# Block rows turned by VectorE in 32x128 pieces instead of by TensorE, and pair weights for eight blocks at once

## What was changed

TensorE's `block_x` is gone. VectorE turns the rows by sixteen operations per block, each from 32 rows and 128 values into 32 partitions of bank 2: twelve (row groups 0 to 2) behind the low part of x of the block before, four (row group 3) behind the low part of h. Block 1 has its own place for the turned parts (`RXT1`), so that blocks 0 and 1 are both turned ahead of the loop. The weight columns come by a transfer of their own for eight blocks at once, in three VectorE operations per eight blocks, and the row loads leave these eight values out. The diff, without the declarations:

```diff
@@ -175,6 +175,11 @@
             return [R[0:rows, at + h * size + k * n:at + h * size + (k + 1) * n] for h in range(2)], rows, n
 
         RXT = view(34816, 2, KD, P)
+        RXT1 = view(WSZ, 2, KD, P)
+
+        def rxt(b):
+            return RXT1 if b == 1 else RXT
+
         RHT = view(35840, 2, HC, P)
         xrows = [R[:, 36864 + ROW * s:36864 + ROW * (s + 1)].bitcast(f32) for s in range(4)]
         tcmp = R[:, 36864:36864 + (MAXB + 1) * NE].rearrange("p (b e) -> p b e", e=NE)
@@ -206,6 +211,12 @@
         def stored_through(t):
 
             return 16 * sum(STAGED[i] == STAGED[t] for i in range(t + 1))
+
+        def w_ext(b, n):
+
+            at = 2 * TOPK * (b % (4 * EARLY))
+            pairs = crow[:, at:at + 2 * TOPK * n].rearrange("p (b c) -> p b c", b=n)
+            return pairs[:, :, 0:TOPK], pairs[:, :, TOPK:2 * TOPK]
 
         yring = [scratch[:, D * s:D * (s + 1)] for s in range(4)]
 
@@ -220,7 +231,7 @@
         iota_b = crow[:, 432:432 + MAXB + 1]
         block_e = small[:, 0, HPAD:HPAD + MAXB + 1]
         block_w = small[:, 1, HPAD:HPAD + MAXB]
-        picked = small[:, 1, HPAD + MAXB + 1:HPAD + MAXB + 1 + TOPK]
+        picked = small[:, 1, HPAD + MAXB + 1:HPAD + MAXB + 1 + EARLY * TOPK].rearrange("p (b k) -> p b k", k=TOPK)
         gwt = GWT[:, :, :].rearrange("p k e -> p (k e)")
         iota_e, iota_j, down_e = gwt[:, 0:NE], gwt[:, NE:2 * NE], gwt[:, 2 * NE:3 * NE]
         bstf = bst[:, :, :].rearrange("p t s -> p (t s)")
@@ -581,6 +592,7 @@
                     pool.wait_ge(fw_lo, SHP + PIECES)
                 elif e < NWS:
                     pool.wait_ge(o_mm, SHD)
+                    pool.wait_ge(u3_mm, 2)
                 else:
                     freed = pool.value_load(tab[0:1, MAXB + 1 + e - NWS:MAXB + 2 + e - NWS], min_val=1, max_val=MAXB + 1)
                     pool.wait_ge(blk_done, freed)
@@ -847,6 +859,17 @@
             shared_hi(5)
             shared_hi(6)
 
+            def load_weights(b):
+
+                n = min(EARLY, MAXB - b)
+                if b == 0:
+                    act.wait_ge(sh_st[5], 16 * STAGED.count(5))
+                elif b >= 4 * EARLY:
+                    act.wait_ge(w_ok, 3 * (b // EARLY - 3))
+                at = 2 * TOPK * (b % (4 * EARLY))
+                act.dma_start(crow[:, at:at + 2 * TOPK * n].rearrange("p (b c) -> p b c", b=n),
+                              xs_dram[b * P:(b + n) * P, D:ROW].rearrange("(b p) c -> p b c", p=P)).then_inc(w_ld, 16)
+
             def load_block(b):
                 if b == 0:
                     act.wait_ge(tab_ok, 1)
@@ -860,19 +883,23 @@
                     for k in range(1, TOPK):
                         act.wait_ge(sc_st[k], 16 * TILES + 16)
                 if b >= 4:
-                    act.wait_ge(w_ok, b - 3)
-                    act.wait_ge(xr_ps, b - 3)
+                    act.wait_ge(xr_tr, b - 3)
+                if b < MAXB and b % EARLY == 0 and b:
+                    load_weights(b)
                 if b < MAXB:
-                    act.dma_start(xrows[b % 4], xs_dram[b * P:(b + 1) * P, :]).then_inc(xs_ld[b % 4], 16)
+                    act.dma_start(xrows[b % 4][:, 0:D], xs_dram[b * P:(b + 1) * P, 0:D]).then_inc(xs_ld[b % 4], 16)
+                    if b == 1:
+                        load_weights(0)
                 else:
                     j = b - MAXB
                     act.wait_ge(x1_st, 16 * LATE)
                     act.dma_start(xrows[b % 4][:, 0:D], x1_dram[j * P:(j + 1) * P, :]).then_inc(xs_ld[b % 4], 16)
 
             def block_x_hi(b):
-                act.wait_ge(xr_ps, b + 1)
-                act.wait_ge(*((u3_mm, b) if b else (o_mm, SHD - 1)))
-                nc.scalar.activation(RXT[:, 0], tiled(bank(2)), ACT.Copy).then_inc(xr_hi, 1)
+                act.wait_ge(xr_tr, b + 1)
+                if b != 1:
+                    act.wait_ge(*((u3_mm, b) if b else (o_mm, SHD - 1)))
+                nc.scalar.activation(rxt(b)[:, 0], tiled(bank(2)), ACT.Copy).then_inc(xr_hi, 1)
 
             def block_h1(b):
 
@@ -899,7 +926,7 @@
                     act.wait_ge(sh_st[b], 16 * STAGED.count(b))
                 if b >= 2:
                     act.wait_ge(y_st[b % 2], 16 * (b // 2))
-                act.wait_ge(w_ok, b + 1)
+                act.wait_ge(w_ok, 3 * (b // EARLY + 1))
                 nc.scalar.activation(yring[b % 4], bank(4 + 3 * (b % 2)), ACT.Copy, scale=block_w[:, b:b + 1]).then_inc(y_cp, 1)
                 act.wait_ge(y_cp, b + 1)
                 act.dma_start(ys_dram[b * P:(b + 1) * P, :], yring[b % 4]).then_inc(y_st[b % 2], 16)
@@ -914,6 +941,7 @@
             shared_silu(9)
             shared_hi(8)
             block_x_hi(0)
+            block_x_hi(1)
             act.wait_ge(rows_init, 16 * (INIT_COPIES + TOPK + 1))
             def out_root(n):
                 t0, t1 = NORM_GROUPS[n]
@@ -931,7 +959,7 @@
                     block_h1(b)
                 if b:
                     block_h_hi(b - 1)
-                if b + 1 < NBT:
+                if 0 < b < NBT - 1:
                     block_x_hi(b + 1)
                 if b < MAXB:
                     block_silu(b)
@@ -1292,7 +1320,7 @@
 
 
             def block_x_lo(b):
-                lo_part(xr_hi, b + 1, RXT[:, 1], tiled(bank(2)), RXT[:, 0], xr_lo)
+                lo_part(xr_hi, b + 1, rxt(b)[:, 1], tiled(bank(2)), rxt(b)[:, 0], xr_lo)
 
             def block_mul(b):
 
@@ -1304,13 +1332,38 @@
             def block_h_lo(b):
                 lo_part(ht_hi, b + 1, RHT[:, 1], bank(3)[:, 0:HPAD].rearrange("p (c t) -> p c t", c=HC), RHT[:, 0], ht_lo)
 
-            def block_weight(b):
+            def turn_groups(b, groups):
+
+                turned = bank(2).rearrange("p (k a i) -> p a k i", k=KD, a=4)
+                rows = xrows[b % 4][:, 0:D].rearrange("p (k q j) -> p q k j", k=KD, q=4)
+                for a in groups:
+                    for q in range(4):
+                        ins = nc.vector.transpose(turned[32 * q:32 * (q + 1), a], rows[32 * a:32 * (a + 1), q])
+                return ins
+
+            def block_turn(b):
 
                 dve.wait_ge(xs_ld[b % 4], 16 * (b // 4 + 1))
-                if b:
-                    dve.wait_ge(w_ok, b)
-                nc.vector.scalar_tensor_tensor(picked, xrows[b % 4][:, D + TOPK:ROW], block_e[:, b:b + 1], xrows[b % 4][:, D:D + TOPK],
-                                               ALU.is_equal, ALU.mult, accum_out=block_w[:, b:b + 1]).then_inc(w_ok, 1)
+                dve.wait_ge(*((xr_lo, b) if b else (h3_ok, SHD - 1)))
+                turn_groups(b, range(3))
+
+            def block_turn_rest(b):
+                turn_groups(b, range(3, 4)).then_inc(xr_tr, 1)
+
+            def block_weights(b):
+
+                n = min(EARLY, MAXB - b)
+                steps = 3 * (b // EARLY)
+                dve.wait_ge(w_ld, 16 * (b // EARLY + 1))
+                if steps:
+                    dve.wait_ge(w_ok, steps)
+                ws, ids = w_ext(b, n)
+                expert = block_e[:, b:b + n].unsqueeze(2).to_broadcast([P, n, TOPK])
+                nc.vector.tensor_tensor(picked[:, 0:n], ids, expert, ALU.is_equal).then_inc(w_ok, 1)
+                dve.wait_ge(w_ok, steps + 1)
+                nc.vector.tensor_tensor(picked[:, 0:n], picked[:, 0:n], ws, ALU.mult).then_inc(w_ok, 1)
+                dve.wait_ge(w_ok, steps + 2)
+                nc.vector.tensor_reduce(block_w[:, b:b + n], picked[:, 0:n], AX.X, ALU.add).then_inc(w_ok, 1)
 
             def late_add(j):
 
@@ -1335,20 +1388,29 @@
                 t0, t1 = NORM_GROUPS[n]
                 norm_variance(slice(t0, t1), TILES + t1)
 
+            block_turn(0)
+            block_turn_rest(0)
             block_x_lo(0)
-            block_weight(0)
+            block_turn(1)
+            block_turn_rest(1)
             evacuate(NBS - 1)
+            block_x_lo(1)
+            block_weights(0)
             for b in range(NBT + 1):
                 if b > MAXB + 1:
                     late_add(b - MAXB - 2)
                 if b:
                     block_h_lo(b - 1)
+                if 0 < b < NBT - 1:
+                    block_turn_rest(b + 1)
                 if b < NBT:
                     block_mul(b)
-                if b + 1 < NBT:
+                if 0 < b < NBT - 1:
                     block_x_lo(b + 1)
-                    if b + 1 < MAXB:
-                        block_weight(b + 1)
+                if b < NBT - 2:
+                    block_turn(b + 2)
+                if b + 1 < MAXB and (b + 1) % EARLY == 0:
+                    block_weights(b + 1)
 
                 if b == MAXB:
                     out_stats(0, 4)
@@ -1718,18 +1780,11 @@
             def weights(e, at, size):
                 return R[:, bass.ds(((e + 3) & (NWS - 1)) * WSZ + at, size)]
 
-            def block_x(b):
-
-                pe.wait_ge(xs_ld[b % 4], 16 * (b // 4 + 1))
-                for k in range(KD):
```

(12 more changed lines are left out.)

## What the kernel has to compute

```python
logits = einsum('ed,btd->bte', gate_w, x)              # 16 experts
scores = sigmoid(logits) + gate_b
weights, indices = top_k(scores, 4)
weights = weights / weights.sum(-1, keepdims=True)
h1 = einsum('btd,edc->btec', x, w1_routed)             # 512 -> 352
h2 = einsum('btd,edc->btec', x, w3_routed)
h3 = silu(h1 * h2)
experts_out = einsum('btec,ecd->bted', h3, w2_routed)  # 352 -> 512
routed_out = einsum('bted,bte->btd', experts_out, router_probs)
x = layernorm(x + shared_out + routed_out)
```

## Baseline

| quantity | before |
|---|---|
| median of 3 runs | 1079.92 us (1079.76 to 1080.83) |
| the profiled execution's own time | 1082.5 us |
| its span | 1080.7 us |
| PE busy | 1069.1 us (99%) |
| DVE busy | 452.4 us (42%) |
| ACT busy | 382.5 us (35%) |
| POOL busy | 600.3 us (56%) |
| TensorE's granted clock, mean | 0.997 |
| x and h transposes on PE, L1725 and L1740 | 49.7 and 40.8 us |

### Profiler output for the unedited kernel

How to read it: one execution, slowest core, us unless ns; L and a number is a source line. 1 busy time by engine, 2 the same in 40 slices (tenths; PEclk the granted TensorE clock), 3 DMA queues, 4 the chain that set the end, 5 groups by cost and what they waited for, 6 DMA issues and landing times.

```text
span 1080.7 us, 17788 instructions
## 1 busy us (share of the span) xinstructions
PE 1069.1 (99%) x5783; PEld 940.0 (87%) x5783; DVE 452.4 (42%) x989; ACT 382.5 (35%) x711; POOL 600.3 (56%) x597
## 2 busy tenths in 40 slices
PE   8999999999999999999999999999999999999997
PEld 7888888888888888788899999999999999999996
DVE  5355443346653345984223332323333333322236
ACT  4234322215333222522333333333333333333335
POOL 4120410013004005457779997999897957988883
PEclk9999999999999999999999999999999999999999
DMA  6210255640006798259965569566655654599997
GB/s 216 90 29 1 90 173 195 221 165 25 1 1 216 273 316 261 79 180 333 327 230 166 172 187 235 167 186 177 183 178 162 186 151 145 153 220 222 218 213 203
DMA packets 92147, 187.59 MB, mean 174 GB/s; under 512 B 12736, under 2 KB 41920, under 8 KB 90912
## 3 DMA queue, kind: packets, MB, share of 16 engines
q10 hardware_dynamic: 27392, 89.26, 24.4%
q1 hardware_dynamic: 48480, 60.23, 18.9%
q0 software_dynamic: 16192, 36.97, 15.0%
HBM read 138.19 MB, written 89.98 MB: 211 GB/s over the span
## 4 chain that ended last, share of the span: by engine, by line
PE 98%; DVE 1%; ACT 0%; DMA 0%; issue 0%; ACTq 0%
PE ps L1379 87%; PE ps L1725 3%; PE ps L1740 2%; PE ps L1385 1%; PE ps L1555 1%; PE ps L1521 1%; DMA acc<-_attn_hidden_states_dram 0%; DVE bst L1325 0%; DVE R L974 0%; PE ps L1432 0%; PE ps L1489 0%; PE ps L1425 0%; PE ps L1604 0%; ACT L884 0%; ACT R L875 0%
## 5 line engine op out<-in xcount | busy, mean ns | idle before, releaser
L1379 PE MATMUL ps<-R 128*128 (+3 forms) x4719 | 1006.6, 367 | 2.7 <-DVE R L974 2.5
L1379 PEld LDWEIGHTS ps<-R 128*128 128x128 f32 (+1 forms) x4719 | 820.0, 188 | 115.8 <-issue 6.0
L974 DVE TENSOR_TENSOR R<-ps,R 128x512 fp32r<-128x512 f32 (+1 forms) x290 | 186.9, 650 | 428.6 <-ACT R L893 263.9
L530 POOL TENSOR_TENSOR R<-raw,R 128x352 fp32r<-128x352 f32 (+2 forms) x176 | 183.0, 1040 | 13.8
L491 POOL TENSOR_TENSOR R<-raw,ones 128x512 fp32r<-128x512 f32 x27 | 31.2, 1156 | 263.7 <-PE ps L1379 214.4
L528 POOL TENSOR_TENSOR R<-raw,ones 128x352 fp32r<-128x352 f32 (+2 forms) x176 | 153.4, 872 | 38.5 <-PE ps L1379 21.1
L610 POOL DMA_INDIRECT acc<-expert_rows_dram,pos x64 | 99.6, 1556 | 19.7 <-issue 18.0
L625 ACT ACTIVATE R<-ps 128x512 fp32r<-128x512 f32 x124 | 70.3, 597 | 92.4 <-PE ps L1555 46.2
L875 ACT ACTIVATE R<-ps 128x512 fp32r<-128x512 f32 x83 | 49.8, 600 | 148.6 <-PE ps L1725 148.6
L903 ACT ACTIVATE scratch<-ps,small 128x512 f32<-128x512 f32 x79 | 54.5, 690 | 99.0 <-PE ps L1379 83.8
L575 POOL DMA_INDIRECT sorted_tokens_dram<-acc,pos x64 | 64.6, 1010 | 40.7 <-DVE pos L1228 21.5
(11 more groups left out here) (150 smaller groups left out, 528.7 us busy)
## 6 DMA issues: line engine op xcount, KB each, us to landing
raw<-in_L_ffn_w_routed_dram SPq DMA_DIRECT2D x128, 176.0 KB, 2.5
R<-sorted_tokens_dram ACTq DMA_DIRECT2D x79, 260.0 KB, 3.1
sorted_tokens_dram<-_attn_hidden_states_dram ACTq DMA_DIRECT2D x5, 4095.0 KB, 14.6
expert_rows_dram<-scratch ACTq DMA_DIRECT2D x79, 256.0 KB, 3.7
raw<-in_L_ffn_w_routed_dram SPq DMA_DIRECT2D x32, 256.0 KB, 3.2
acc<-_attn_hidden_states_dram SPq DMA_DIRECT2D x23, 256.0 KB, 4.5
raw<-in_L_attn_c_attn_w_dram SPq DMA_DIRECT2D x17, 256.0 KB, 5.7
out_dram<-acc SPq DMA_DIRECT2D x16, 256.0 KB, 2.7
```

The source lines that it names most:

```text
L530: nc.gpsimd.tensor_tensor(lo, src, hi.bitcast(f32), ALU.subtract).then_inc(fw_lo, 1)
L974: nc.vector.tensor_tensor(dst, src, hi.bitcast(f32), ALU.subtract).then_inc(done, 1)
L1379: ins = nc.tensor.matmul(dst, lhs(a), rhs(b_), start=first and i == 0, stop=last and i == 2)
```

## Expected

TensorE was taken to set the routed stage's pace and GpSimd's gathers the end: of some 36 us saved only 21.1 count, plus 1 to 2 us in the tail, so 1079.9 us becomes 1058 us, range 1050 to 1073.

## On the chip

Run time went up by 8.6%.

The changed kernel takes 1174.09 us (median; 1172.59 to 1174.93), the kernel before in the same comparison 1080.38 us. The ratio is 1.0863, 95% interval 1.0844 to 1.0882: slower by 8.6%. The profiled execution has a span of 1170.8 us, 90.1 us more than before.

What follows compares the result with a forecast made beforehand.

Steps and rivals of the forecast that it cites:

- TensorE sets the pace and would save 0.44 us per block: Routed stage: blocks follow every 6.70 us, 0.44 us of each being x's four transposes; without them the period falls to about 6.26.
- One operation of 128 elements costs 0.19 us: VectorE, per block: each small operation estimated at about 0.19 us from rows of 512-element and tiny operations; sixteen cost 3.1 us.
- The twelve behind the low part of x fit into 3.46 us of idle time and the four behind the low part of h into 0.82 us: VectorE's order within a block: twelve need 2.3 us where it idled 3.46, four need 0.77 us where it idled 0.82.
- The way to the other side, a transpose of 0.33 us: VectorE at 0.33 us or more per transpose sets a 7.0 us period, kernel about 1105 us; slower given 0.13.
- The end does not follow TensorE alone, the gathers cap the gain near 21 us: Kernel's end: GpSimd's 64 gathers waited for TensorE only 21.1 us, so only that much of some 36 us reaches them.
- The work ahead of the loop: Turning blocks 0 and 1 before the routed loop: the prediction has no term for it.

## Review

### Why the prediction was wrong

**Main cause of the outcome.** VectorE has to do sixteen 32x128 transposes per block, and each of them writes to another group of 32 partitions than the one ahead of it. None overlaps with its neighbour: they stand 0.334 us apart, sixteen are 5.35 us per block, VectorE has only 0.30 us of gaps left, and the block takes 7.42 us instead of 6.70. With the outputs put so that four in a row stay in one group of 32 partitions, all else equal (the data are then not turned as the kernel needs them), twelve took 2.73 instead of 4.01 us and the kernel 1083.3 instead of 1174.1 us. The Trainium skill, VectorE: DVE Perf Modes, "Two Vector instructions with no wait between them", states a rule for this, as a model: an instruction whose input or output starts in another quadrant of 32 partitions than the last one's in the same memory is held until all earlier Vector instructions have finished. The traces agree: the starts are 0.334 us apart at a duration of 0.324 us where the output moves each time. Where it moves every fourth time, the second to fourth of a group start 0.24, 0.19 and 0.19 us behind the one ahead, before that one has ended, and the first of the next group starts 0.29 us behind the one ahead, which took 0.27 to 0.28 us. That the input's moving alone holds an operation, no run here shows.

**TensorE sets the pace and would save 0.44 us per block: held, as far as TensorE goes.** With a single 128x512 transpose per block the step was 6.30 us (6.26 were forecast). In the changed kernel VectorE set 7.42 us instead.

**One operation of 128 elements costs 0.19 us: this is the step that failed.** The figure was taken from statistics operations on all 128 partitions that follow one another in the same partitions and overlap. For such operations it is right: copies of 128x128 stood 0.20 us apart. For this change it measured 0.334 us, and sixteen cost 5.35 us instead of 3.1. The pieces: 0.20 us for 128 elements when operations overlap; 0.10 us more for the copies that move between groups of 32 partitions (0.302); 0.03 us more for turning instead of copying there (0.334). The elements were not mis-priced: a transpose of 512 elements takes 0.722 us, of 128 elements 0.324, which is 1.04 ns per element and 0.19 us that each operation pays whatever its elements. The Trainium skill, Vector Engine (DVE) Microarchitecture Reference, section 3.8, states one element per cycle and lane in the transpose mode. The runs agree in so far as the price grew with the elements of a partition and not with the number of partitions (0.717 us for 128x512, 0.722 for 32x512); how long a cycle is, they don't show.

**The twelve behind the low part of x fit into 3.46 us of idle time and the four behind the low part of h into 0.82 us: failed with it.** The room was read rightly: with transposes of 32x512 at the same places, three in 2.19 us and one in 0.72, the step was 6.31 us. The sixteen of the change take 4.01 and 1.34 us, and then everything behind them in VectorE's order is late: the low part of h by 0.64 us, and with the four the high part of x, for which ScalarE waited 233.6 us in all.

**The way to the other side, a transpose of 0.33 us, had the price and the mechanism right and the time wrong.** It was given a small chance and no reason why the price should be 0.33. It named a period of 7.0 us and 1105 us; its own terms, 16 times 0.33 and 1.8, make 7.1 us and about 1111. The period was 7.42 us, since 5.35 us of transposes and 1.77 us of other work leave out 0.30 us of gaps, the waits of VectorE for its own results and for the high part of x among them. And it counted the usual step alone: the first multiplication came 10.7 us later, since blocks 0 and 1 are turned ahead of it (two times 5.37 us; 2.1 us of the delay were there before the turning began, 508.49 against 506.37 us at the last sum of the shared expert ahead of it), and 20.8 us went into unusual steps. Three waits of VectorE for row loads are 8.7 us of these. With VectorE saturated, the three weight operations lengthen every eighth step by about 0.55 us (7.96), and the statistics make two steps at the end 10.05 and 12.80 us long. The rest is not taken apart here.

**The end does not follow TensorE alone, the gathers cap the gain near 21 us: held, where it could be tested.** With one 128x512 transpose per block TensorE's steps were 0.40 us shorter, which over 82 blocks is 33 us, and the span fell by 25.0 us, with the first gather 23.1 us earlier, GpSimd's wait for TensorE down to 3.8 us from 21.1, and the statistics waiting for the gathers. The kernel took 1057.5 us. In the changed kernel TensorE was late instead, and GpSimd waited 93.2 us for it.

**The work ahead of the loop was put at nothing: a second step that failed.** That 1057.5 us is so near to the forecast of 1058 is luck, as the turning there cost 0.72 us per block and not the 3.1 us that were reckoned. The run nearest to 3.1 us, with transposes of 32x512 (2.9 us per block), had a step of 6.31 us and still took 1072.7 us: its first multiplication came 6.3 us later than before, some steps early in the loop were long (9.1 and 10.1 us), and the first gather came only 9.6 us earlier. With the outputs kept in one group of 32 partitions for four transposes in a row (3.65 us per block) the first multiplication came 8.0 us later, GpSimd waited 26.5 us for TensorE, no less than before, and so the gathers didn't start earlier although the step was 0.3 us shorter.

**The weights part** was given no price. Alone, with TensorE turning x as before, it measured a ratio of 1.0025 (1.0015 to 1.0034); in the changed kernel its operations lengthen nine steps by about 0.55 us each.

### What to carry to other kernels

Price small VectorE operations by the distance of their starts in a row of the same kind, and check that the rows you price from move between groups of 32 partitions as the new ones will; overlapping ones don't tell the price of those that can't overlap. When work moves to an engine with idle time between dependent operations, add up its whole cycle, gaps included, and what it does ahead of the loop and at its end: at 5.35 us of new work and 1.77 us of old on a period of 6.26 there was no room. Neighbours that stay in one group of 32 partitions overlap, but another order alone can't bring that here: the sixteen operations of a real transposition go from each of four input groups to each of four output groups once, so with every one of them the input's group or the output's moves. By the rule of the Trainium skill cited above all of them would be held in any order; here only the moving of the output was measured.

### What the runs showed of the hardware

- A VectorE transpose costs the same on 128 partitions as on 32: 0.717 us for 128x512, 0.722 us for 32x512.
- Sixteen 32x128 transposes: 5.35 us when the output moves to another 32 partitions each time, 3.65 us (2.73 and 0.92) when it moves every fourth time, together with the input. Within such a group of four the third and fourth start 0.19 us behind the one ahead.
- Writing to PSUM instead of SBUF adds 0.02 us to a 32x128 transpose (0.334 against 0.314 us apart, in one run).
